# Attention units of a decoder layer taken in pairs: one score stage for a self batch, one product with V for two units, mask and maximum on VectorE, exponential on ScalarE, new plan

### What does this kernel compute?

```python
# self attention, per batch and head
scores = q @ k.T / sqrt(16)
scores = where(causal, scores, -inf)
h = softmax(scores, -1) @ v
x = x + (concat(h) @ Wo + bo)
# cross attention, 375 context rows
energy = where(mask == 0, -1e20, q @ k.T)
x = x + (concat(softmax(energy / 16, -1) @ v) @ Wo.T + bo)
# then: experts (top 2 of 8), a recurrent scan in chunks, output projection
```

### What was edited?

- One score stage for a self batch: `S` runs for unit 0 of the batch alone and writes the scores of both units, 16 heads, into four banks, four heads to a bank. The mask matmuls and their tiles `idb` and `cmb` go, and with them the stage `consts` that made them.
- Mask and maximum in one: `max` of a self unit becomes, for each head, the fused add-and-reduce that the cross units use (112 columns, mask from the constants), writing to `scs`. The query scale changes sign, so the mask is +1e30, and the reduction is a minimum of the negated scores.
- The exponential moves ahead of the transpose: `sb` is now on ScalarE, four exponentials of 112 columns for each half, in place in `scs` with a bias of each row. `xp` keeps its shape and becomes a copy. `scs` gets a second buffer.
- One product with V (`pv`) and one copy (`oT`) for two units: the two self units of a batch, cross units 0 and 1, cross units 2 and 3.
- The order of units becomes cross 0, cross 1, two self, cross 2, cross 3. RP becomes 4.
- New charged durations and rank corrections for all kinds of stages, those of experts and scan too; the charge for leaving a tiling mode of TensorE now depends on the mode; the charged landing time of a gather (`gk`) goes from 3.3 to 4.2.

```diff
-RP, RA, RC, RT, RS = 3, 3, 3, 2, 2
+RP, RA, RC, RT, RS = 4, 3, 3, 2, 2
-            [("c", b, 0), ("c", b, 1), ("c", b, 2)]
-            + ([("s", b + 3, 0), ("s", b + 3, 1)] if b + 3 < NB else []) + [("c", b, 3)]])
+            [("c", b, 0), ("c", b, 1)]
+            + ([("s", b + 3, 0), ("s", b + 3, 1)] if b + 3 < NB else []) + [("c", b, 2), ("c", b, 3)]])
+def score(u):
+    return u if u[0] == "c" else ("s", u[1], 0)
+def close(u):
+    return ("s", u[1], 1) if u[0] == "s" else ("c", u[1], u[2] | 1)
...
-        "es": (0.31, 0.42), "cpc": (0.42, 0.54), ...
+        "es": (0.31, 0.42), "sbs": (0.76, 0.86), "cpc": (0.42, 0.54), ...
-SWITCH, SHUN = 0.09, 0.0
+LEAVE = {"full": 0.19, "row": 0.125, "column": 0.2, "half": 0.19, "wide": 0.09}
-    LANDS = {..., "gk": 3.3, ...}
+    LANDS = {..., "gk": 4.2, ...}
...
 # Plan.unit
+        if score(u) == u:
+            add("T", ("S", u), ..., [("V", ("max", close(u) if self_ else u, j)) for j in range(4)], ...)
-                add("V", ("sb", u, i), 0.53, r - 60, [("V", ("max", u, 2 * i + 1)), ("T", ("tq", back(1), i))])
+                add("A", ("sb", u, i), 0.76, -10, [("V", ("max", u, 2 * i + 1))])
+        if close(u) == u:
+            add("T", ("pv", u), ...)
+            add("A", ("oT", u), ...)
...
 # TensorE, self scores
-                        for j in range(4):
-                            mm(ps[0:S, bks[j], 0:2 * S], idb[0:S, 0:S], cmb[:, :, :].rearrange("p a n -> p (a n)"), True, False)
-                        for i in range(2):
-                            for j in range(4):
-                                last = mm(ps[0:S, bks[j], S * i:S * i + S], qT[p, b % 2, i, g, :], kT[p, b % 2, i, g, :], False, i == 1)
+                        for h in range(2):
+                            for i in range(2):
+                                for j in range(4):
+                                    p, c = slice(32 * j, 32 * j + 32), S * (2 * h + i)
+                                    last = mm(ps[0:S, bks[j], c:c + S], qT[p, b % 2, i, h, :], kT[p, b % 2, i, h, :])
...
 # VectorE, self maximum
-                        e.tensor_reduce(nms[:, m % 2, 2 * j:2 * j + 2], ps[0:S, bk, 0:2 * S].rearrange("p (g n) -> p g n", g=2),
-                                        axis=X, op=ALU.max).then_inc(v_mx, 1)
+                        if j % 2 == 0 and m >= 2:
+                            e.wait_ge(t_tq, 2 * m - 3 + j // 2)
+                        for i in range(2):
+                            last = e.tensor_tensor_reduce(scs[:, m % 2, j // 2, 2 * (j % 2) + i, :], ps[0:S, bk, S * (2 * g + i):S * (2 * g + i) + S],
+                                                          cst[0:S, C_CB:C_CB + S], 1.0, 3e38, ALU.add, ALU.min,
+                                                          nms[:, m % 2, 2 * j + i:2 * j + i + 1])
+                        last.then_inc(v_mx, 1)
...
 # ScalarE
+                elif what == "sb":
+                    e.wait_ge(v_mx, 4 * turn[u_] + 2 * i + 2)
+                    for h in range(4):
+                        last = e.activation(scs[:, n % 2, i, h, :], scs[:, n % 2, i, h, :], ACT.Exp,
+                                            bias=nms[:, n % 2, 4 * i + h:4 * i + h + 1], scale=-1.0)
+                    last.then_inc(a_sb, 1)
-                    e.activation(pT[0:S, n % RP, 4 * S * i:4 * S * i + 4 * S], ps[0:S, slot["tq", u_, i][0], 0:4 * S], ACT.Exp
+                    e.activation(pT[0:S, n % RP, 4 * S * i:4 * S * i + 4 * S], ps[0:S, slot["tq", u_, i][0], 0:4 * S], ACT.Copy
-                        e.activation(oT[:, 0, 2 * g:2 * g + 2, :], cols(bk, 2, S), ACT.Copy).then_inc(a_oT, 1)
+                        e.activation(oT[:, 0, :, :], cols(bk, 4, S), ACT.Copy).then_inc(a_oT, 1)
-                        e.activation(oT[:, 1, g, :], ps[:, bk, 0:S], ACT.Copy).then_inc(a_oT, 1)
+                        e.activation(oT[:, 1, g - 1:g + 1, :], cols(bk, 2, S), ACT.Copy).then_inc(a_oT, 1)
```

More of the change, by code:

```diff
@@ L131, in kind, with drain @@
     return what
-STARTS = {"S": "row", "cross_q": "half", "stx": "wide", "at": "half", "tm": "half", "pv": "column"}
-ENDS = {"S": "row", "cross_q": "half", "stx": "wide", "at": "half", "tm": "half", "pv": "column"}
-SWITCH, SHUN = 0.09, 0.0
+MODE = {"S": "row", "cross_q": "half", "stx": "wide", "at": "half", "tm": "half", "pv": "column"}
+LEAVE = {"full": 0.19, "row": 0.125, "column": 0.2, "half": 0.19, "wide": 0.09}
+SHUN = 0.0
 def modes(stage):
-    return STARTS.get(stage[0], "full"), ENDS.get(stage[0], "full")
+    return (MODE.get(stage[0], "full"),) * 2
+def drain(a, b):
+    return LEAVE[a] if a != b else 0.0
 class Plan:
@@ L169, in before @@
                 return (what, u, at - 1)
-            units, n = (self.units, self.turn[u]) if what in self.BOTH else (self.alike[u[0]], self.nth[u])
+            units, n = {"S": (SCORES, NSC[u]), "pv": (CLOSES, NCL[u]), "oT": (CLOSES, NCL[u]), "max": (self.units, self.turn[u])
+                        }.get(what, (self.alike[u[0]], self.nth[u]))
             if n == 0:
@@ L193, in build @@
             add("A", ("ones", i), 1.6, -380 + i, at=2.0)
-        add("A", ("late", 0), 1.2, -100, [("T", ("S", UNITS[LATE]))])
+        add("A", ("late", 0), 1.2, -100, [("T", ("S", score(UNITS[LATE])))])
         add("T", ("combine", 0), 0.3, -230, release=("V", ("combine", 0)), at=12.0)
@@ L200, in build @@
         for i in range(2 * NE):
-            add("P", ("fold", i), 0.9, 150 + i, [("S", ("later", NE // 2 + NE // 2 * (i // NE))), ("T", ("S", F_UNITS[i]))])
+            add("P", ("fold", i), 0.9, 150 + i, [("S", ("later", NE // 2 + NE // 2 * (i // NE))), ("T", ("S", score(F_UNITS[i])))])
         for b in range(NB):
@@ L234, in build @@
         for i in range(NB):
-            add("S", ("zero", i), 0.35, 390, [("T", ("S", Z_UNITS[i]))])
+            add("S", ("zero", i), 0.35, 390, [("T", ("S", score(Z_UNITS[i])))])
         for i in range(1 + NE):
-            add("S", ("later", i), 0.5, 400, [("T", ("S", L_UNITS[i]))])
+            add("S", ("later", i), 0.5, 400, [("T", ("S", score(L_UNITS[i])))])
         for g in range(NG):
@@ L283, in unit @@
             for i in range(3):
[L284 to L289 removed]
+                add("T", ("tp", u, i), 0.4, -2000, [("A", ("ex", u, i + 1))] + free, ("A", ("cp", u, i)))
+                add("A", ("cp", u, i), 0.43, -5, [("T", ("tp", u, i))] + free)
+        if close(u) == u:
+            both = [("s", u[1], 0), u] if self_ else [("c", u[1], u[2] - 1), u]
+            add("T", ("pv", u), 0.4 if self_ else 0.65, -1000,
+                [("A", ("xp", w, 1) if self_ else ("cp", w, 2)) for w in both]
+                + [("T", ("nrm", "sc".index(u[0]), u[1] - 1))] + values, ("A", ("oT", u)))
+            add("A", ("oT", u), 0.36 if self_ else 0.27, 0, [("T", ("pv", u))])
     def output(self, k, b, r):
         add = self.add
[L293 removed]
+        last = [("A", ("oT", ("s", b, 1)))] if k == 0 else [("A", ("oT", ("c", b, g))) for g in (1, 3)]
         add("T", ("nrm", k, b), 0.42, r, last + [("T", ("onT", k, b - 1))], ("V", ("nrm", k, b)))
@@ L442, in banks @@
             found = [(max(when[j], when[j + 1], at), [j, j + 1]) for j in range(7) if j in when and j + 1 in when]
-        elif stage[0] == "S" and stage[1][0] == "s":
-            found = [(max(at, *(when[j] for j in (a, a + 1, c, c + 1))), [a, a + 1, c, c + 1]) for a in range(7)
-                     for c in range(a + 2, 7) if {a, a + 1, c, c + 1} <= when.keys()]
         else:
@@ L482, in run @@
                         continue
-                turn = SWITCH if eng == "T" and modes(stage)[0] != mode else 0.0
+                turn = drain(mode, modes(stage)[0]) if eng == "T" else 0.0
                 at = max(t, clock[eng] + SLACK[eng] + SHUN * turn)
@@ L1597, in _ @@
                     kind, b, g = stage[1]
-                    n, bk, k = turn[stage[1]], slot["pv", stage[1]][0], "sc".index(kind)
-                    if b >= 1 and g == 0:
+                    n, bk, k = NCL[stage[1]], slot["pv", stage[1]][0], "sc".index(kind)
+                    if b >= 1 and g == 1:
                         e.wait_ge(t_nr[k], b)
```

177 lines of the change are left out of this document (77 added, 100 removed), and 54 rows, old and new, of tables (BIAS, COST).

### Where does the old version spend its time?

One profiled execution on the slowest core, in us unless ns is written; L12 is line 12 of the kernel. 1 busy time (PEld: TensorE's weight loads), 2 busy tenths in 40 slices (PEclk: granted clock), 3 DMA queues, 4 the chain that ended last, 5 costly groups with the idle time before them and its releaser, 6 DMA issues.

```text
span 408.2 us, 11331 instructions
## 1 busy us (share of the span) xinstructions
PE 386.7 (95%) x3867; PEld 294.0 (72%) x3867; DVE 301.2 (74%) x985; ACT 287.6 (70%) x782; POOL 135.1 (33%) x193
## 2 busy tenths in 40 slices
PE   8899999999989999999997989998999999999994
PEld 6686787777767778777675547564768788888883
DVE  2879788778698778787675897985557776987662
ACT  4133858868669698999997587676885676667551
POOL 4503143023027444434012860532032244333220
PEclk9999999999999999999999999999999999999999
DMA  7969745443246430233002135536233222212101
GB/s 194 173 154 339 268 164 147 122 117 137 80 116 196 142 85 18 42 83 87 2 13 75 44 143 168 195 128 220 109 110 122 62 79 56 83 47 65 53 13 44
DMA packets 23207, 45.88 MB, mean 112 GB/s; under 512 B 2792, under 2 KB 14792, under 8 KB 23152
## 3 DMA queue, kind: packets, MB, share of 16 engines
q1 hardware_dynamic: 20704, 36.59, 29.6%
q0 software_dynamic: 2048, 7.34, 6.5%
q10 hardware_dynamic: 400, 1.22, 1.0%
HBM read 26.80 MB, written 18.35 MB: 111 GB/s over the span
## 4 chain that ended last, share of the span: by engine, by line
PE 74%; DVE 11%; DMA 5%; issue 5%; ACT 2%; POOL 1%; SPq 0%; DVEq 0%; ACTq 0%; POOLq 0%
PE ps L830 55%; PE ps L833 19%; DVE sc L1254 3%; DMA kv<-kd_d,idk 2%; DMA kd_d<-kd 1%; DMA xs<-xs_d 1%; DVE nms L1261 1%; DVE qkT L1209 1%; DMA xs_d<-y,idu 1%; DVE y L1287 1%; DVE kd L1443 1%; DVE sq L1308 1%; POOL xs_d L1790 1%; POOL kv L1831 0%; DVE kd L1437 0%
## 5 line engine op out<-in xcount | busy, mean ns | idle before, releaser
L1586 ACT ACTIVATE sc<-sc,nm 112x375 f32<-112x375 f32 x128 | 76.3, 614 | 3.9 <-DVE nm L1254 3.7
L1254 DVE CUSTOM_DVE_ANT_0 sc<-ps,mkb 112x375 f32<-112x375 f32 x128 | 64.9, 542 | 18.6 <-PE ps L830 18.4
L830 PE MATMUL ps<-wm,xsT 128*128 x168 | 59.9, 493 | 2.6 <-DVE eti L1366 1.5
L833 PEld LDWEIGHTS ps<-cst,sc 112*125 112x125 f32 x384 | 47.5, 188 | 10.5 <-issue 5.0
L833 PE MATMUL ps<-cst,sc 112*125 112x112 f32 x384 | 54.9, 280 | 0.0
L1594 ACT ACTIVATE pT<-ps 125x448 f32<-125x448 f32 x96 | 50.5, 552 | 2.9 <-PE ps L833 2.5
L830 PEld LDWEIGHTS ps<-wm,xsT 128*128 128x128 f32 x168 | 30.2, 190 | 21.8 <-issue 20.4
L1580 ACT ACTIVATE pT<-ps 112x448 f32<-112x448 f32 x32 | 16.7, 543 | 22.4 <-PE ps L833 22.0
L830 PE MATMUL ps<-cxT,cqT 32*112 32x375 f32 x256 | 28.5, 517 | 1.8 <-DVE nm L1254 1.3
L1261 DVE TENSOR_REDUCE nms<-ps 112x2 f32<-112x224 f32 x64 | 22.3, 382 | 9.9 <-PE ps L830 9.8
L1692 ACT ACTIVATE okb<-okb,sm 112x64 f32<-112x64 f32 x64 | 21.4, 337 | 9.0 <-DVE sm L1489 8.7
(11 more groups left out here) (234 smaller groups left out, 940.6 us busy)
## 6 DMA issues: line engine op xcount, KB each, us to landing
kd_d<-kd SPq DMA_DIRECT2D x21, 384.0 KB, 2.6
xs_d<-xs SPq DMA_DIRECT2D x8, 896.0 KB, 5.3
wm<-in_wmoe SPq DMA_DIRECT2D x8, 768.0 KB, 4.3
cxp<-in_ctx SPq DMA_DIRECT2D x8, 420.4 KB
cxT<-in_ctxT SPq DMA_DIRECT2D x32, 93.8 KB, 3.4
xs<-xs_d SPq DMA_DIRECT2D x21, 128.0 KB, 2.1
mki<-in_mask SPq DMA_DIRECT2D x8, 164.1 KB, 4.2
out<-xbo SPq DMA_DIRECT2D x8, 112.0 KB, 1.9
```

The lines of the kernel that those rows point to most:

```text
L830: return e.matmul(o, l, r, start=start, stop=stop)
L833: return e.transpose(o, i, ident[0:n, 0:n])
L1254: e.tensor_tensor_reduce(sc[:, m % RS, j, :], ps[0:S, bk, 0:NK], mkb[:, b % 2, :], 1.0, 3e38, ALU.add, ALU.min, nm[:, m % RS, j:j + 1]).th ...
L1586: e.activation(sc[:, n % RS, j, :], sc[:, n % RS, j, :], ACT.Exp, bias=nm[:, n % RS, j:j + 1], scale=-1.0).then_inc(a_ex, 1)
```

### How long did it take before?

| | us |
|---|---|
| median of three runs (408.22 to 410.63) | 408.93 |
| profiled execution, its own time | 408.2 |
| its span, first to last instruction | 408.2 |
| TensorE busy, share of the span | 386.7, 95% |
| VectorE busy | 301.2, 74% |
| ScalarE busy | 287.6, 70% |
| GpSimd busy | 135.1, 33% |

### What was expected?

TensorE was taken to bound 37 to 164 us, ScalarE 164 to 216, with no engine full from 12 to 37. Terms -2.0 - 1.0 - 0.4 - 1.5 = -4.9 us: median 408.9 to 404.0 us, range 400 to 407.

### Faster or slower?

Change in run time: -1.2%.

The changed kernel takes 404.74 us as the median of four runs (404.11 to 406.06). The kernel before, run beside it, took 409.78 (408.22 to 411.55). The ratio is 0.9877 with a 95% interval from 0.9832 to 0.9922: faster by 1.2%. The forecast was 404.0. The sum met the time, and by luck: of its terms the start came out with the wrong sign, and the stretch behind attention gained more than was forecast.

A forecast was written before the change was run, and what follows sets the result against it.

The forecast's parts named there:

- likeliest case: Whole kernel: faster, below 406.9 us, chance 0.65; same had 0.18 and slower 0.17.
- The start, -2.0 forecast: 12 to 37 us: TensorE's reduction shows in part despite a longer ScalarE chain, -2.0 us, bounds -3.4 and +1.
- Queues and buffers: Loads wait on score stages by number but run stages ahead; costed at nothing, bounds -1 and +2 us.
- The middle, -1.0 forecast: 37 to 164 us: the bound changes from TensorE to ScalarE, stage takes 126 us, -1.0, bounds -7.0 and +7.
- 123.3 us: ScalarE's work from 37 to 164 us: 98.32 plus 23 halves at 1.12, less 0.8.
- 97% or more: Sign for the forecast: ScalarE that full from the first cross exponential to the end of attention.
- waits on the self exponentials: Sign against the forecast: TensorE waits of several us on them.
- the slower case: 37 to 164 us: ScalarE starves TensorE, 92% fill, stage 134 us, +7.0, total 415.5 us; chance 0.17.
- The cross-only stage, -0.4 forecast: 164 to 216 us: ScalarE is full and loses 6.5 pair copies' saving of 0.05 each, -0.4 us.
- Behind attention, -1.5 forecast within 5.2: 216 us to the end: same work in a new order, -1.5 us, bounds -5.2 and +5.2.
- the mechanism named: Behind attention: a better order can save one DRAM gather wait, such as one of 5.21 us; a worse adds one.
- The end of attention: Sign for the forecast: attention, ending at 216 us before, ends near 212.5.

The follow-up runs named there:

- e4b: Kernel before, attention and start untouched, with the stages behind attention in the changed kernel's order on each engine: 410.5 us, ratio 1.0048.
- a0: The changed kernel run again without an edit, as the measure for runs beside it: 404.85 us, ratio 0.9873 to the kernel before.
- e1: The changed kernel with the three late loads issued by GpSimd instead of ScalarE: 403.72 us, ratio 0.9892 to the kernel before.
- e7: The changed kernel with the late loads on GpSimd and the product with the wxs weights moved behind the first self scores: 401.79 us.
- e2: The changed kernel with two of the four self exponentials of each half left out: 399.65 us, ratio 0.9763 to the kernel before.
- e3: The changed kernel with as many TensorE products as the removed mask matmuls put back, overwritten by the scores: 410.95 us, ratio 1.0038.
- e5: The changed kernel with the stages behind attention in the order of the kernel before, on every engine: 410.61 us, ratio 1.0029.
- e8: e7 with each self unit's second half in the old form, VectorE subtracting the maxima before one ScalarE exponential: 404.47 us.
- e9: e7 with the second half's maxima subtracted by GpSimd and one exponential of 448 columns on ScalarE: 405.93 us, ratio 0.9924.
- e10: e9 with the subtractions of both halves on GpSimd: 406.57 us, ratio 0.9916 to the kernel before.

### Why was the prediction right, and where it was not?

*The time.* 404.0 against 404.74, with the direction at its likeliest case. That they meet is luck. Forecast were -2.0, -1.4 and -1.5 for the start, the attention behind it and the rest; measured +2.8, -3.1 and -4.5 (the last with the 0.8 of the step to the experts). So attention as a whole, forecast at -3.4, gave -0.3 in this pair of profiles and nothing against e4b's, and a gain behind it that was three times the forecast made up for that (-2.8, still near twice, with a0's profile).

*The start, -2.0 forecast: the failed step.* The engines' loads in it look near: TensorE 19.8 us forecast and 20.18 measured from 12 to 37, VectorE 17.8 and 17.04, ScalarE 16.7 and 17.98; but the fixed cut no longer holds the same stages, and 1.2 us of TensorE's are its slow clock. What failed is the sentence that TensorE's reduction would show, with a bound of +1 (measured +2.8), and in "Queues and buffers" the one that the loads "run stages ahead". That holds for SP's. The late loads are ScalarE's, wait on a score stage too, and ScalarE had just been given 12 halves of new work around them. e1 shows their price, 1.6 to 2.6 us; e7 shows 1.4 more for one product moved ahead of the first scores to wait for its weights. What is left in e7, 1.2 us over the kernel before, has the 2.2 us of work in it that moved ahead of the first cross scores; how much of it is the longer chain of a half stays open.

*The middle, -1.0 forecast.* (What the prediction calls the copy at L1580 is the exponential of the kernel before; its wait was read rightly.) Prices and TensorE's share (116.8 forecast, 118.20 measured from 37 to 164) were right. The term that was mis-sized is ScalarE's, 123.3 us, where 115.56 were measured. Two halves of the 23 came before 37 us (84 exponentials, so 21 halves): 2.2 us. And 98.32, the base, was busy time of a waiting engine: a copy that stands alone counts its whole 0.54, in a dense row only 0.43 to 0.44. Each wait ends in such an instruction; the kernel before has 39 there, the changed one 15, and 24 at 0.11 are 2.6 us. Together 123.3 - 2.2 - 2.6 = 118.5; the other 2.9 us stay open. So the bound didn't change engine. It is shared: TensorE lost 8.1 us of work from the first cross scores to the last product (173.11 to 165.04; some 2.2 of it moved ahead), its idle time rose from 4.6 to 9.6, and 3.1 of the 8.1 arrived. e2 and e3 put a price on both: of each microsecond four to five tenths show on ScalarE, nine on TensorE. "97% or more" for ScalarE was wrong as well, 164.53 of 174.6 us are 94%. The waits on the self exponentials, named in the prediction as a sign against it, came true with 4.0 us; the slower case that they belong to did not, since its 123.3 us of work weren't there.

*The cross-only stage, -0.4 forecast.* ScalarE is still the full engine, 51.41 of 52 us, with TensorE at 50.49. Nothing speaks against the term, and no run measures it alone.

*Behind attention, -1.5 forecast within 5.2.* Measured -4.5 (-2.8 with a0's profile), within the bounds, but not by the mechanism named alone: TensorE's waits on gathers fell from 1.7 us to 0.2 (0.5 in a0), those on the routing tables (`eti`, 1.5) and the last `fin` (1.8) went too. That the new order is better by itself is refuted by e4b; that the old one fits the new attention no better is e5. Each of the two orders is good behind the attention with which it was found. Which of its edges (banks, the end of the last batches, a queue) makes the fit stays open.

*The end of attention* was forecast near 212.5, counted from 216. But 216 was a cut of the earlier trace rows; the last product with V of the kernel before ends at 219.7, so the forecast, like for like, is 216.3. It came at 219.4; with the start mended it is 215.4.

*What is best.* e7, 401.79 us: faster than both kernels. No version that relieved ScalarE further and computes the same (e8, e9, e10) was below it.

### What carries over to other kernels?

When a stage is moved or renumbered, look up everything that waits on its count, on every engine's queue, and ask what the issuing engine will be doing at that moment: an issue on a compute engine's queue holds that engine, here ScalarE for 2.4 to 3.2 us by three of them. When an engine takes over work, convert its busy time to steps before adding (here a copy counts 0.54 us when it stands alone and 0.43 in a dense row), and where two engines both stand over 90% let each pay part of a change, as e2 and e3 measure it, instead of naming one bound. An order found by a search belongs to the durations with which it was found: treat any replanning as a change of its own, here worth up to 17 us, and test it with the instructions unchanged. And look at more than one profile of each kernel before booking a gain to a stage: here a slow first projection moved one profile by 1.7 us, and the last stage differed by 1.7 between two profiles of the same kernel.

### What did the runs show of the hardware?

Three DMA issues held ScalarE for 3.15 us in one profile of the changed kernel and 2.36 in the other; the one of `xbo` took 2.18 and 0.64 us, each time with an issue of SP open beside it (10.21 and 9.09 us), and 0.57 without one in the kernel before. The same first projection took 3.73 us in the first profile of the kernel before and 2.01 in e4b. After standing 3.00 us TensorE was granted 0.50 of its clock from 25 to 27 us and 0.67 on the mean to 29; after standing 2.20 us at the same place in a0 it kept full clock. After waits of under 1 us, at the first cross scores, it was granted 0.60 on the mean of 45 to 47 us and 0.55 of 47 to 49 in the first profile (their 16 products took 2.29 us) and full clock in a0 (1.53 us). GpSimd subtracted 448 columns in 0.94 us, less than the 1.25 estimated from its 0.73 for 256, while VectorE needed 0.62.
